# A sixth field read by matmuls, layers 2 and 3 turned, and the first work reordered in a recommendation kernel

## The diff under test

- Field 11 is the sixth that is read by matmuls; its part of the bank lies in z_ps, and TensorE waits for `picked` before the interactions. 20 fields are gathered.
- The tables are rounded to bfloat16 by ScalarE; VectorE subtracts.
- Layer 2 has the samples on the partitions: four matmuls of 256 columns in place of eight of 128. Bias, ReLU and layer 3 are two VectorE instructions per tile (`finish`), and each tile's results are stored by SyncE with a DMA of its own.
- From tile 2 on W's blocks are transposed, and VectorE's two copies of them into the block diagonal made, ahead of the pairs of A; in tiles 0 and 1 ahead of the pairs of W. In tile 0 VectorE makes two of the four W copies as in the others.
- The block diagonal is cleared by ScalarE from a small pattern with the ones in it. VectorE's first work has another order.

```diff
-FIELDS = (3, 5, 6, 8, 9, 10, 11, 12, 0, 1, 2, 4, 7) + tuple(range(NA, NF))
-PICKED = 5
+FIELDS = (3, 5, 6, 8, 9, 10, 12, 0, 1, 2, 4, 7, 11) + tuple(range(NA, NF))
+PICKED = 6
...
-PICK0_BEFORE = 17
+PICK0_BEFORE = 13
+ROUNDED_BEFORE = (1, 9)
...
+            def store_result(t):
+
+                sp.wait_ge(y_ready, t + 1)
+                sp.dma_start(out[bass.ds(t * P, P), :], y_sb[:, bass.ds(t, 1)]).then_inc(out_done, 16)
...
-            for t in range(NT):
+            move_products(0)
+            sp.wait_ge(fills, TILE1)
+            sp.dma_start(bt2_wt3, bt2_and_wt3.partition_broadcast(P)).then_inc(bt2_wt3_in, 16)
+            move_products(1)
+            for t in range(2, NT):
+                store_result(t - 2)
                 move_products(t, last=t == NT - 1)
-
-            sp.wait_ge(y_ready, NT)
-            sp.dma_start(out.rearrange("b o -> o b"), y_sb).then_inc(out_done, 16)
-            sp.wait_ge(out_done, 16)
+            for t in range(NT - 2, NT):
+                store_result(t)
+            sp.wait_ge(out_done, NT * 16)
...
-            nc.vector.memset(zero[:], 0.0).then_inc(zero_ready, 1)
+            nc.vector.memset(empty_bd[:], 0.0).then_inc(empty_cleared, 1)
             nc.vector.memset(pairs[:, :, ONE:ONE + 1], 1.0)
-            nc.vector.memset(bd[0][:], 0.0).then_inc(cleared_vec, 1)
...
+            def subtract_part(i):
+
+                dve.wait_ge(split_hi, i + 1)
+                nc.vector.tensor_tensor(whole, whole, small_part(i), ALU.subtract).then_inc(split_rest, 1)
...
+            def fill_block_diagonal(t, par):
+
+                dve.wait_ge(xe_ready[1], t + 1)
+                dve.wait_ge(bd_cleared, 1 if isinstance(t, int) and t == 0 else 2)
+                for g in range(BD_BY_SCALAR, NG):
+                    last = nc.vector.tensor_copy(bd_part(par, 1, g), xe_part(1, g))
+                last.then_inc(bd_by_vector, 1)
...
             def form_pairs(x, t, par, last=False):
-                transpose_set(x, t, par)
+                first = isinstance(t, int) and t < 2
+                if x == 0:
+                    gathers_landed(0, t, par)
+                    dve.wait_ge(picked, t + 1)
+
+                    dve.wait_ge(bd_ready, t)
+                    dve.wait_ge(pairs_ready[1], t)
+                    transpose_set(0, t, par)
+                else:
+                    dve.wait_ge(pairs_ready[0], t + 1)
+                if first == (x == 1):
+
+                    gathers_landed(1, t, par)
+                    transpose_set(1, t, par)
+                transpose_own(x, t, par)
+                if first == (x == 1):
+                    fill_block_diagonal(t, par)
                 if x == 1 and not last:
 
                     copy_ids(t + 2, par)
...
+            def finish(t):
+
+                dve.wait_ge(h2_done, t + 1)
+                dve.wait_ge(bt2_wt3_in, 16)
+                nc.vector.tensor_tensor(h2_sum, h2_ps[:, 0:H2], bt2_wt3[:, 0:H2], ALU.add).then_inc(h2_added, 1)
+                dve.wait_ge(h2_added, t + 1)
+                nc.vector.scalar_tensor_tensor(h2_sum, h2_sum, 0.0, bt2_wt3[:, H2:2 * H2], ALU.max, ALU.mult,
+                                               accum_out=y_sb[:, bass.ds(t, 1)]).then_inc(y_ready, 1)
...
-            fold_a()
+
+            split_dense_weights()
             add_parts(0, 0)
             form_pairs(0, 0, 0)
-            split_dense_weights()
+            fold_a()
+            choose(1)
+            split_dense()
             form_pairs(1, 0, 0)
-            choose(1)
             fold_v()
...
                     form_pairs(0, t + u, u)
                     form_pairs(1, t + u, u)
+                    finish(t + (u - 2))
...
+                if not last:
+                    pe.wait_ge(picked, t + 2)
                 interactions(t, 0)
-                if not first:
-                    layer3(t - 1)
                 interactions(t, 1)
```

More of the change, by code:

```diff
@@ L47 @@
 PARTS = 3
+BESIDE_H1 = 5
 ONE_SLOT = NA
@@ L206, in emptied_s_at, with dlrm_kernel @@
     return fills_before(t) + m + 1
-def dlrm_kernel(nc, dense, ids, picked_ids, tables, small_tables, wt1, wt1_dense, wt2, columns, w1, w2, out):
+def dlrm_kernel(nc, dense, ids, picked_ids, tables, small_tables, wt1, wt1_dense, wt2, columns, bt2_and_wt3, w1, w2, out):
     DD, BATCH = dense.shape
@@ L241, in dlrm_kernel @@
         wt2_sb = sb("wt2_sb", [P, C1, H2])
-        columns_sb = sb("columns_sb", [P, C1 + C2 + C2 + 1])
+        columns_sb = sb("columns_sb", [P, C1 + 1])
         b2k = sb("b2k", [P, 1])
-        zero = sb("zero", [P, 1])
+        empty_bd = sb("empty_bd", [P, NJ, NG])
         row_ids = sb("row_ids", [P, CHUNKS], I32)
@@ L252, in dlrm_kernel @@
         h1_sb = sb("h1_sb", [P, C1, P])
-        h2_sb = sb("h2_sb", [P, C2, P])
-        bt1_sb, bt2_sb = columns_sb[:, 0:C1], columns_sb[:, C1:C1 + C2]
-        wt3_sb, b2_sb = columns_sb[:, C1 + C2:C1 + 2 * C2], columns_sb[:, C1 + 2 * C2:C1 + 2 * C2 + 1]
+        bt1_sb, b2_sb = columns_sb[:, 0:C1], columns_sb[:, C1:C1 + 1]
         v = sb("v", [P, NF * VS])
-        y_sb = v[0:1, 0:BATCH]
+        bt2_wt3, h2_sum, y_sb = v[:, 0:2 * H2], v[:, 2 * H2:3 * H2], v[:, 3 * H2:3 * H2 + NT]
         wt1d = sb("wt1d", [P, H1], F32R)
@@ L268, in dlrm_kernel @@
         tables_sb = staged[:, 0:PICKED * CHUNKS * K]
-        whole = tables_sb[0:CHUNK_ROWS].rearrange("p (f c k) -> p f c k", c=CHUNKS, k=K)
+        whole = tables_sb[0:CHUNK_ROWS].rearrange("p (f c k) -> p c f k", c=CHUNKS, k=K)
         ring = [psum(f"ring{i}") for i in range(RING)]
@@ L284, in dlrm_kernel @@
         ident_ready = sem("ident_ready")
-        cleared_vec = sem("cleared_vec")
-        ones_set = sem("ones_set")
+        empty_cleared, empty_ready = sem("empty_cleared"), sem("empty_ready")
         ids_ready = [sem(f"ids_ready{i}") for i in range(2)]
@@ L293, in dlrm_kernel @@
         split_hi, split_rest = sem("split_hi"), sem("split_rest")
-        small_ready = sem("small_ready")
         chosen_ready = sem("chosen_ready")
@@ L297, in dlrm_kernel @@
         picked = sem("picked")
-        zero_ready, bd_cleared = sem("zero_ready"), sem("bd_cleared")
+        bd_cleared = sem("bd_cleared")
         w1_folded = sem("w1_folded")
@@ L316, in dlrm_kernel @@
         h1_done, h1_ready = sem("h1_done"), sem("h1_ready")
-        h2_done, h2_ready = sem("h2_done"), sem("h2_ready")
+        h2_done = sem("h2_done")
         packed_of_a, packed_of_w = sem("packed_of_a"), sem("packed_of_w")
@@ L321, in dlrm_kernel @@
         last_h1_done, last_h1_out = sem("last_h1_done"), sem("last_h1_out")
-        last_h2_out = sem("last_h2_out")
-        y_done, y_ready = sem("y_done"), sem("y_ready")
+        bt2_wt3_in = sem("bt2_wt3_in")
+        h2_added, y_ready = sem("h2_added"), sem("y_ready")
         out_done = sem("out_done")
@@ L343, in weight_part @@
             return vt[0:rows, b:b + m, :], ring_of(n)[0:rows, 0:m * P].rearrange("r (j h) -> r j h", h=P)
-        y_part = h2_ps[0:1, C2 * P:C2 * P + P]
-        last_h2_ps = (h2_ps, h1_ps)
         def bd_part(par, x, g):
@@ L357, in xe_part, with small_part, picked_parts @@
             return xe[K * g:K * g + K, :, XE0[x]:XE0[x] + SETS[x]]
+        def small_part(i):
+            return small[0:CHUNK_ROWS, :, :, i, :]
+        def picked_parts(f0, f1):
+            n = (f1 - f0) * PARTS * K
+            if f0 < BESIDE_H1:
+                return h1_ps[:, f0 * PARTS * K:f0 * PARTS * K + n]
+            c = 2 * P + (f0 - BESIDE_H1) * PARTS * K
+            return z_ps[:, c:c + n]
         def own_fields(x):
@@ L462, in copy_ids @@
                 nc.vector.tensor_copy(ids_now[par][:], ids_sb[:, bass.ds(t, 1), :]).then_inc(ids_ready[par], 1)
-            nc.vector.memset(zero[:], 0.0).then_inc(zero_ready, 1)
+            nc.vector.memset(empty_bd[:], 0.0).then_inc(empty_cleared, 1)
             nc.vector.memset(pairs[:, :, ONE:ONE + 1], 1.0)
-            nc.vector.memset(bd[0][:], 0.0).then_inc(cleared_vec, 1)
+            dve.wait_ge(empty_cleared, 1)
+            for g in range(NG):
+                last = nc.vector.memset(empty_bd[K * g:K * g + K, ONE_SLOT, g:g + 1], 1.0)
+            last.then_inc(empty_ready, 1)
             nc.vector.memset(w1s[:, ONE_A:AW], 0.0)
@@ L508, in add_parts @@
                 dve.wait_ge(picks_done, t + 1)
[L509 to L512, removed]
+                for f0, f1 in ((0, BESIDE_H1), (BESIDE_H1, PICKED)):
+                    last = nc.vector.tensor_reduce(
+                        emb[par][:, K * (FETCHED[0] + f0):K * (FETCHED[0] + f1)].rearrange("p (f k) -> p f k", k=K),
+                        picked_parts(f0, f1).rearrange("p (f i k) -> p f k i", i=PARTS, k=K),
+                        mybir.AxisListType.X, ALU.add)
+                last.then_inc(picked, 1)
             dve.wait_ge(w1_in, 16)
@@ L531, in _ @@
                                   ).then_inc(w1_spare, 1)
-            dve.wait_ge(bd_cleared, 1)
-            set_ones(1)
```

(90 more changed lines are left out.)

## The program it belongs to

```python
def _cin_layer(x_prev, x0, W, b):
    return jnp.einsum('bik,bjk,hij->bhk', x_prev, x0, W) + b[None, :, None]

e = jnp.stack([tbl_0[ids[:, 0]], ..., tbl_25[ids[:, 25]]], axis=1)   # 1024 x 26 x 32
x1 = _cin_layer(e, e, W1, b1)       # 128 maps of 26 x 26 pairs
x2 = _cin_layer(x1, e, W2, b2)      # 128 maps
z = jnp.sum(jnp.concatenate([x1, x2], axis=1), axis=-1)
h = jnp.concatenate([z, dense_ctx], axis=1)              # 256 + 16 columns
h = jnp.maximum(h @ W_top1 + b_top1, 0.0)                # 512
h = jnp.maximum(h @ W_top2 + b_top2, 0.0)                # 256
y = h @ W_top3                                           # 1024 x 1
```

## Baseline

| | |
|---|---|
| median of three runs | 265.74 us (265.55 to 272.39) |
| profiled execution, its own time | 265.31 us |
| its span in the profile | 263.3 us |
| busy: TensorE / VectorE / ScalarE / GpSimd | 234.1 / 172.3 / 157.5 / 169.6 us |
| GpSimd's gathers (line 445) | 168, busy 168.8 us, idle ahead of them 54.9 us |
| TensorE's wait ahead of tile 0's products (line 865) | 9.96 us, from 30.4 to 40.37 |
| first products of tile 1, of tile 7 | at 70.70, at 230.54 us |
| layer 3's matmuls (line 939) | 28 (seven tiles), 4.2 us |

### Its profile

How to read it: one execution, slowest core, us unless ns; L and a number is a source line. 1 busy time by engine, 2 the same in 40 slices (tenths; PEclk the granted TensorE clock), 3 DMA queues, 4 the chain that set the end, 5 groups by cost and what they waited for, 6 DMA issues and landing times. The chain is left out here.

```text
span 263.3 us, 6079 instructions
## 1 busy us (share of the span) xinstructions
PE 234.1 (89%) x2277; PEld 220.1 (84%) x2277; DVE 172.3 (65%) x392; ACT 157.5 (60%) x293; POOL 169.6 (64%) x175
## 2 busy tenths in 40 slices
PE   0799608977999999998999999989999999999986
PEld 0456308976999899998999899979998999899985
DVE  7976989999890789078906991599259915950000
ACT  5366873739657465747674766476647664766313
POOL 2787777787777777777777777777777777100000
PEclk9999965999999999999999999999999999999999
DMA  7942100213312330233123312321332123002200
GB/s 255 358 170 59 15 12 14 48 36 61 67 24 59 71 67 15 68 68 71 12 68 66 68 14 67 66 67 15 68 65 63 18 67 62 18 2 54 55 8 1
DMA packets 16337, 16.21 MB, mean 62 GB/s; under 512 B 5577, under 2 KB 13801, under 8 KB 16194
## 3 DMA queue, kind: packets, MB, share of 16 engines
q1 hardware_dynamic: 9746, 11.82, 16.1%
q0 software_dynamic: 5376, 2.76, 8.0%
q10 hardware_dynamic: 1200, 1.43, 1.6%
HBM read 10.03 MB, written 0.00 MB: 38 GB/s over the span
## 5 line engine op out<-in xcount | busy, mean ns | idle before, releaser
L445 POOL DMA_INDIRECT emb<-in_tbl,ids_now x168 | 168.8, 1005 | 54.9 <-issue 50.9
L865 PE MATMUL ring<-bd,pairs 128*91 128x108 f32 (+1 forms) x1024 | 100.1, 260 | 13.3 <-issue 10.0
L865 PEld LDWEIGHTS ring<-bd,pairs 128*91 128x91 f32 (+1 forms) x1024 | 98.0, 168 | 14.9 <-issue 14.8
L722 ACT ACTIVATE prod<-ring 91x432 f32<-91x432 f32 (+1 forms) x128 | 67.4, 529 | 30.3 <-PE ring L865 29.8
L576 DVE TENSOR_TENSOR pairs<-own,xe 128x896 f32<-128x896 f32 (+1 forms) x64 | 54.1, 913 | 0.3
L722 ACT ACTIVATE bd<-xe 32x416 f32<-32x416 f32 x50 | 48.3, 966 | 9.5 <-DVE xe L554 7.9
L879 PE MATMUL z_ps<-prod,vt 128*128 128x128 f32 x416 | 49.7, 277 | 1.9 <-DMA extra_sb<-prod 1.1
L879 PEld LDWEIGHTS z_ps<-prod,vt 128*128 128x128 f32 x416 | 47.6, 192 | 3.8 <-issue 2.2
L509 DVE TENSOR_REDUCE emb<-h_ps 128x160 f32<-128x480 f32 x8 | 5.2, 656 | 51.1 <-PE h_ps L904 43.2
L501 DVE TENSOR_SCALAR chosen<-ids_across,row_of 125x640 bf16<-125x640 int32 x64 | 31.7, 566 | 0.0
L1027 PE MATMUL ring<-w1s,w2t 128*128 128x365 f32 x52 | 19.8, 539 | 8.9 <-DVE w1s L530 8.4
(11 more groups left out here) (68 smaller groups left out, 158.3 us busy)
## 6 DMA issues: line engine op xcount, KB each, us to landing
emb<-in_tbl,ids_now POOLq DMA_INDIRECT x168
ids_across<-in_picked_ids SPq DMA_DIRECT2D x8, 320.0 KB, 3.7
extra_sb<-prod SPq DMA_DIRECT2D x24, 78.0 KB
prod<-prod SPq DMA_DIRECT2D x8, 175.5 KB
w2t<-in_L_rec_W SPq DMA_DIRECT2D x1, 1216.0 KB, 10.5
cross_sb<-prod SPq DMA_DIRECT2D x72, 6.5 KB
prod<-prod SPq DMA_DIRECT2D x8, 143.0 KB
wt_sb<-in_W_top SPq DMA_DIRECT2D x2, 512.0 KB, 12.6
```

Source lines behind the costliest of these rows:

```text
L445: pool.indirect_dma_start(out=emb[par][:, K * f:K * f + K], out_offset=None, in_=tables[f][:, :], in_offset=bass.IndirectOffsetOnAxis(ap=i ...
L722: return nc.scalar.activation(dst, src, ACT.Copy)
L865: mm = pe.matmul(tile_bank(t, m)[0:ROWS[x], u * NJ * NG:(u + 1) * NJ * NG], pairs[:, s, ROW0[x]:ROW0[x] + ROWS[x]], bd[par][:, s].rearrang ...
```

## A guess before measuring

The prediction took a closed loop of 27.3 us per tile, over GpSimd's 25.3 and TensorE's 25.7, to bound the kernel. It summed 265.7 + 4 (loop) - 1 (start) - 0.5 (tail) to about 268 us, 80% range 260 to 274.

## Measured

The edit cost 17.6% of the run time.

The median is 313.28 us (311.15 to 319.59, four runs) against 265.84 us before: ratio 1.1762, 95% interval 1.1669 to 1.1856. The profiled execution after took 319.59 us by its own time, span 317.6 us; it is the longest of its four. Some executions of a kernel are slower than its others: ratios and intervals here compare the fast ones alone, medians are of all.

A forecast was written before the change was run, and what follows sets the result against it.

The forecast's parts named there:

- a closed loop: Middle tiles: SyncE fetches the next ids only after VectorE's tile and a store; 0.8 us over today's, five tiles, +4 us.
- The loop itself: VectorE's tile, choosing, pick, store and ids per middle tile: 27.3 us, over GpSimd's 25.3 and TensorE's 25.7.
- VectorE and picking: The loop's part without store and ids: 20.5 us before, 22.7 us with the change's additions.
- landing 3.7 us after issue or somewhat later: Ids' fetch in the loop: time from issue to landing; with the store's and ids' issues 4.6 us.
- only as an issue: SyncE's store ahead of the ids' fetch: its issue priced at 0.5 us or more.
- layer 3's round trip: End of the kernel: the tail loses this round trip, a gain of 0.5 us.
- a gain of 1 us: Start: clearing, rounding and ones leave VectorE, but choosing a second tile and W copies precede the first products; 1 us gained.
- the prediction's estimate for TensorE: TensorE per tile: loses layer 3 and block diagonal waits, gets 8 more picking matmuls; about 25.7 us.
- The rival in which the loop hides behind TensorE: Middle tiles: ids land sooner or choosing is shorter; six tiles at 25.7 us give 259 us; no separate chance given.

## Review

### Why the prediction was wrong

The prediction was 268 us with a range of 260 to 274; it took 313.28 us. It named the right mechanism, a closed loop (the next ids are fetched only behind VectorE's tile and the store, and choosing, picking and VectorE's next tile wait for the ids), and mis-sized one term of it, the landing of the ids, by a factor of three.

**The main cause.** SyncE now stores the results of an earlier tile, once VectorE has finished the present one, directly ahead of fetching the next tile's ids. The store is 512 bytes as 128 writes of four bytes, one from each partition, and the fetch behind it did not count as landed before the store was through. In the five loops choosing started 9.60, 15.05, 8.79, 7.88 and 13.04 us after the ids' issue, 10.9 on average. In the two longest the ids' 384 KB hardly moved for ten microseconds; in the other three all their packets had ended 3.2 to 4.7 us after the issue, and only the completion was late. In the changed kernel the store's own completion is recorded 7.7 to 8.5 us after its issue, where all its sixteen counts are; and in all 14 fetches of this case that were issued behind such a store the ids' completion came after the store's, as far as both are recorded. How the one holds up the other no run shows. With the same 512 bytes turned into rows and stored as four writes of 128 bytes, in the same place and behind the same wait, choosing started 3.9 to 4.8 us after, and the kernel took 272.76 us. The shape of the store is thus about 40 of the 47 us. It costs them only because the loop waits: with the 128-write store behind the tile's moves, and so without the wait, the ids still took up to 12.25 us, but they were issued ahead of the tile, and the kernel took 271.17 us (ratio to before 1.005).

**The loop itself: right.** The prediction summed VectorE's tile, store, ids, choosing and picking to 27.3 us per tile (its terms add up to 27.45). With the four-row store in its place the ids were issued 27.45 us apart ((217.80 - 108.02) / 4), and from choosing to the next store VectorE and picking took 22.5 us where the prediction had 22.7; with the wait alone, no store at all, 26.2 us apart. The wait costs next to nothing: with the wait and no store in the loop (results stored as rows once at the end) the kernel took 269.31 us (264.65 to 272.63), with neither wait nor store 268.07 us (262.81 to 269.34).

**The step that failed: "landing 3.7 us after issue or somewhat later".** Behind the store it was 10.9 us. The 3.7 us were the median of the kernel before, where nothing of this kind stood ahead of the fetch. The store was counted only as an issue, 0.5 us or more; its issue indeed takes 0.36 us, but what it does to the fetch behind it was left out. One line of the diff showed it: a destination of 128 rows by one float, from one column of 128 partitions.

**The sum, by the traces.** Between the first products of tiles 2 and 7 the changed kernel takes 178.7 us, the kernel with the wait and no store 130.6. Of the 48.0 us, the ids' landings are 36.1 (54.4 against 18.2 in five loops) and the store's issue 2.0. From the start of choosing to the start of adding the parts 8.9 more go (48.4 against 39.5). About half of them lie before picking's end: TensorE, idle until choosing ends, has by then fallen to the 1.2 GHz level (granted clock down to 0.50), and in all five loops 40 picking matmuls take 3.2 to 3.4 us in place of 1.86. Most of the rest are two loops in which VectorE starts adding 2.2 and 2.7 us after picking has ended, for a reason that the profile does not show. That is 47.0 of 48.0.

**The end: a term with the wrong sign.** The prediction took 0.5 us off the end for layer 3's round trip. From tile 7's first products to the end it is 39.1 us, where it was 32.8, for the last store too is 128 four-byte writes: its data are ready at 309.15 us and the span ends at 317.6. With rows stored at the end that stretch is 33.5 us.

**The start: a gain of 1 us that did not come.** Tile 1's first products start at 71.44 us in place of 70.70; the gathers of set W land later than VectorE now wants them (2.4 to 3.2 us of waiting in each of tiles 0, 1 and 2 of the kernel that has neither wait nor store in the loop). In that kernel tiles 3 to 7 start 25.69 us apart, as the prediction's estimate for TensorE said (25.7), and yet it does not show as faster than the 265.94 us of before: its tile 2 starts at 102.65 us, where before it was 97.39, and tile 7 at 233.85, before 230.54. What the tiles give, the start takes. The kernel with the four-row store, whose loop is as long as forecast, is 4.8 us over the forecast of 268 chiefly for the same reason: its tile 2 starts at 101.80 us. Why the gathers land later was not tried.

**The rival in which the loop hides behind TensorE (259 us)** did not happen. That the late fetch collides with the tile's moves was refuted: with the wait alone the same moves were issued behind the same fetch and the ids landed in 3.2 to 4.6 us. That only the store's own queue is held up was refuted as well: fetched by ScalarE's queue, with the store on SyncE's, the ids took 5.2 to 10.4 us in the five loops with a store and 3.72 us in the one without, and the kernel took 316.99 us.

The Trainium skill, in "DMA: Bandwidth & Descriptors", section "Issuing engines are not separate DMA queues", says that transfers run on the same 16 DMA engines whichever engine started them; the two landings of 3.72 and 10.39 us on ScalarE's queue agree with it. Its section "Specifications" puts transfers under 512 bytes down as read-modify-write and below line rate. The trace agrees that 128 four-byte writes are slow (7.7 to 8.5 us to completion); 4 rows of 128 bytes, also under 512, were complete 1.6 to 2.0 us after issue and did not hold up the ids, so the 512 bytes alone do not tell what is slow here. Whether the number of the writes or their size counts, and whether it is the reading back that takes the time, no run shows.

### What to carry to other kernels

Read a small store by its shape, not by its bytes alone: a column of 128 partitions is 128 writes of four bytes, and here it delayed the fetch that was issued behind it, on both queues that were tried. Turn it into rows first (0.2 us on VectorE here), or see that nothing in a loop waits for what is issued behind it; either gave back about 40 us. And before a transfer is put behind a wait for the consumer of its predecessor, write the loop down and price each part in its new place: a latency read where no such store stood ahead is not the one behind it.

### What the runs showed of the hardware

- 128 four-byte writes to DRAM make about 8 us from issue to the end of the span (309.2 to 317.6), against some 2.6 us from the first issue to the end of the span for 32 rows of 128 bytes in four transfers (264.70 to 267.3). The packet time on SyncE's queue was 21.4% of 16 engines' span of 317.6 us in the changed kernel and 16.8% of 267.6 us with the wait alone, for the same 12.61 MB. From the store's issue, ids landed 8.3 to 15.5 us later on SyncE's own queue in the changed kernel and 8.7 to 12.9 us on ScalarE's.
- A transfer whose packets have ended need not be complete: the ids' packets ended at 181.9 us and their completion released VectorE at 187.45. The store's completion counts came until 7.7 to 8.5 us after its issue as 128 four-byte writes, and until 1.6 to 2.0 us as four rows.
- GpSimd's gathers are issued 1.25 us apart, but one at the start took 4.93 us, in the changed kernel and in the one that stores rows at the end; in the kernel before, the longest at the start was 2.94 us. What VectorE or the transfers did to it was not tried.
